# Attention and mixture-of-experts block on one core: VectorE work moved to ScalarE and GpSimd, expert weights trimmed to their rows, the final sums on GpSimd

### Which function is being tuned?

```python
q, k, v = Wq @ target + bq, Wk @ source + bk, Wv @ source + bv      # target = layernorm(x)
dot = mask * (q.T @ k / sqrt(8)) - (1 - mask) * 1e6                 # for each head
x = x + tanh(g_xattn) * (v @ (softmax(dot) * mask).T)
...
scores = sigmoid(xf @ gate_w.T)                                     # xf = layernorm(x), 1024 rows
group_scores = top_k(scores_for_choice of each group, 2).sum(-1)
topk_w = SCALE * chosen scores / their sum
y = sum over the 8 chosen experts of topk_w * ((silu(xf @ Wg.T) * (xf @ Wu.T)) @ Wd.T)
x = x + tanh(g_ffn) * (y + shared_expert(xf))
```

### What was edited?

- Normalisation of x, the mask on the source, the third bf16 part, the row scale, most of the slot sums and the weights of the chosen experts go from VectorE to GpSimd; the first two bf16 parts, the normalised rows h (now two buffers) and the copy of the maxima's transpose go to ScalarE. Biases and masks of the projections are now rank-one matmuls.
- The maxima are split before their transpose, on 128 x 32, instead of after it on 96 x 256; groups are chosen by a sort and a match instead of pairwise comparison; one comparison of 8 x 64 stands for eight accumulating ones.
- TensorE issues two units of scores and the projections of b + 2 ahead of the transposed scores of b. The scatter of b - 1 moves one period back, the zero fills of both tables stand ahead of the slot sums, and GpSimd's order of work is new.
- The down weights are stored as 128 rows and 48 rows instead of twice 88 rows padded to 128: 480 + 48 KB in two DMAs for a tile instead of 608 KB in one.
- The final sums of elements 0 to 6 are made by GpSimd, between its gathers, inside and after the tile loop; VectorE keeps element 7 and starts with each gathered part as it lands.

```diff
+            def load_expert(e, n):
+                sp.dma_start(W[:, n, 0:WN], wexp[bass.ds(e, 1), :, :].rearrange("a p n -> (a p) n")).then_inc(w_in[n], 16)
+                sp.dma_start(W[0:IR, n, WN:NP], wtail[bass.ds(e, 1), :, :].rearrange("a p n -> (a p) n")).then_inc(w_in[n], 16)
...
+            def inputs(b):
+                pool.wait_ge(S["src_in"], 16 * (b + 1))
+                pool.wait_ge(S["mask_in"], 16 * (b + 1))
+                if b:
+                    pool.wait_ge(S["v_proj"], b)
+                scale(xn[:, :], xall[:, b, :], mv1[:, b, 0:1], rsq[:, b:b + 1], ALU.subtract, ALU.mult)
+                mul(srcm[:, :], src[:, :], mrow[:, :], ALU.mult)
+                nc.gpsimd.tensor_copy(mk[:, :], mrow[0:1, :]).then_inc(S["xn_ready"], 1)
+            def last_part(b):
+                pool.wait_ge(S["p1_ready"], b + 1)
+                add(parts[:, :, 2, :], qkr[:, :, :], parts[:, :, 1, :], ALU.subtract).then_inc(S["split_ready"], 1)
+            def row_scale(b):
+                pool.wait_ge(S["mv2_ready"], b + 1)
+                chain.step(scale(ve2[:, :], mv2[:, 1:2], EPS, None, ALU.add))
+                chain.step(add(rs2[:, :], ve2[:, :], powc[:, 0:1], ALU.pow))
+                scale(nm2[:, :], mv2[:, 0:1], rs2[:, :], -1.0, ALU.mult, ALU.mult).then_inc(S["rs2_ready"], 1)
+            def slot_sums(b):
+                pool.wait_ge(S["counted"], b + 1)
+                if b:
+                    pool.wait_ge(S["match_ready"], b)
+                chain.step(scale(nbase[:, :], cums[:, :], -1.0, float(P), ALU.add, ALU.mult))
+                chain.step(add(nbase[:, :], nbase[:, :], lim[:, :], ALU.subtract))
+                chain.step(add(dif[:, :], nbase[:, :], base[:, :], ALU.subtract))
+                chain.step(mul(over[:, :], over[:, :], dif[:, :], ALU.mult))
+                chain.step(add(rank[:, :], rank[:, :], base[:, :], ALU.add))
+                chain.step(add(rank[:, :], rank[:, :], over[:, :], ALU.add))
+                mul(slot[:, :], rank[:, :], Mb[:, :], ALU.mult).then_inc(S["slot_ready"], 1)
+                mul(wsel[:, :], sc[:, :], Mb[:, :], ALU.mult)
+            def keep_tiles(b):
+                chain.step(mul(dif[:, :], dif[:, :], new[:, :], ALU.mult))
+                chain.step(add(base[:, :], base[:, :], dif[:, :], ALU.add))
+                chain.step(scale(newp[:, :], new[:, :], float(P), None, ALU.mult))
+                add(lim[:, :], lim[:, :], newp[:, :], ALU.add).then_inc(S["tables_kept"], 1)
+            def weights(b):
+                pool.wait_ge(S["match_ready"], b + 1)
+                chain.step(mul(match[:, :, :], match[:, :, :], wsel[:, :].unsqueeze(1).broadcast_to([P, TOP, E]), ALU.mult))
+                for n in (32, 16, 8, 4, 2):
+                    chain.step(add(match[:, :, 0:n], match[:, :, 0:n], match[:, :, n:2 * n], ALU.add))
+                chain.step(add(w8[:, :], match[:, :, 0], match[:, :, 1], ALU.add))
+                chain.step(add(wtmp[:, 0:4], w8[:, 0:4], w8[:, 4:8], ALU.add))
+                chain.step(add(wtmp[:, 0:2], wtmp[:, 0:2], wtmp[:, 2:4], ALU.add))
+                chain.step(add(wsum[:, :], wtmp[:, 0:1], wtmp[:, 1:2], ALU.add))
+                chain.step(scale(wsum[:, :], wsum[:, :], 1e-20, None, ALU.add))
+                chain.step(add(wsum[:, :], wsum[:, :], minus[:, :], ALU.pow))
+                scale(wall[:, b, :], w8[:, :], wsum[:, :], SCALE, ALU.mult, ALU.mult).then_inc(S["weights_ready"], 1)
+            def take_index(b):
+                pool.wait_ge(S["idx_ready"], b + 1)
+                pool.wait_ge(S["filled"], min(b + 1, B - 1) * FILL_SIGNAL + FILL_FIRST)
+                chain.step(add(slotp[:, :], slots8[:, :], zeros[:, 0:TOP], ALU.add))
+                if b:
+                    pool.wait_ge(S["scattered"], 16 * TOP * b)
+                chain.step(nc.gpsimd.tensor_copy(idx[:, :], slotp[:, :]))
+            def scatter(b, first, last):
+                for k in range(first, last):
+                    pool.indirect_dma_start(tok_rows, bass.IndirectOffsetOnAxis(idx[:, k:k + 1], 0), h[:, b % 2, :],
+                                            None).then_inc(S["scattered"], 16)
...
             for b in range(B):
-                fill_rows(b * FILL_ROWS + E + NBUF, FILL_ROWS)
-                tail(b)
+                if b >= 2:
+                    take_index(b - 2)
+                    scatter(b - 2, 0, 3)
+                if b:
+                    row_scale(b - 1)
+                if b >= 2:
+                    scatter(b - 2, 3, TOP)
+                    keep_tiles(b - 2)
+                if b + 2 < B:
+                    last_part(b + 2)
+                if b + 3 < B:
+                    inputs(b + 3)
+                if b >= 2:
+                    weights(b - 2)
+                if b:
+                    fill_rows(b * FILL_ROWS + E + NBUF, FILL_ROWS)
                 fill_results(b)
+                if b:
+                    slot_sums(b - 1)
+            take_index(B - 2)
+            scatter(B - 2, 0, 3)
+            row_scale(B - 1)
+            scatter(B - 2, 3, TOP)
+            keep_tiles(B - 2)
+            weights(B - 2)
+            slot_sums(B - 1)
+            take_index(B - 1)
+            scatter(B - 1, 0, TOP)
+            weights(B - 1)
...
+            def combine(b):
+                if b == 0:
+                    pool.wait_ge(S["ysh_ready"], B)
+                pool.wait_ge(yg_in[b], 16 * TOP)
+                rows = YG[:, b, :, :]
+                chain = Order(pool, S["added"])
+                chain.n = ADDS * b
+                chain.step(nc.gpsimd.tensor_tensor(rows, rows, wall[:, b, :].unsqueeze(2).broadcast_to([P, TOP, T]), ALU.mult))
+                for n in (4, 2, 1):
+                    chain.step(nc.gpsimd.tensor_tensor(rows[:, 0:n, :], rows[:, 0:n, :], rows[:, n:2 * n, :], ALU.add))
+                chain.step(nc.gpsimd.tensor_tensor(accp[:, :], rows[:, 0, :], ysh[:, b, :], ALU.add))
+                chain.step(nc.gpsimd.tensor_scalar(accp[:, :], accp[:, :], tg[:, 1:2], None, ALU.mult))
+                if b >= 2:
+                    pool.wait_ge(res_out[b % 2], 16 * (b // 2))
+                chain.step(nc.gpsimd.tensor_tensor(res[:, b % 2, :], accp[:, :], x1all[:, b, :], ALU.add))
+                pool.dma_start(out[b, :, :], res[:, b % 2, :]).then_inc(res_out[b % 2], 16)
             pool.wait_ge(S["stored_ready"], 1)
...
                     pool.indirect_dma_start(YG[:, b, k, :], None, ffn_rows,
-                                            bass.IndirectOffsetOnAxis(idxall[:, b, k:k + 1], 0)).then_inc(yg_in[b], 16)
+                                            bass.IndirectOffsetOnAxis(idxall[:, b, k:k + 1], 0)).then_inc(yg_last[k] if b == B - 1 else yg_in[b], 16)
+                if b:
+                    combine(b - 1)
...
+            def first_part(b):
+                act.wait_ge(S["qk_proj"], b + 1)
+                if b:
+                    act.wait_ge(S["parts_out"], 16 * b)
+                nc.scalar.activation(parts[:, :, 0, :], qkp, ACT.Copy).then_inc(S["p0_ready"], 1)
+            def second_part(b):
+                act.wait_ge(S["r1_ready"], b + 1)
+                nc.scalar.activation(parts[:, :, 1, :], qkr[:, :, :], ACT.Copy).then_inc(S["p1_ready"], 1)
+            def hidden(b):
+                act.wait_ge(S["rs2_ready"], b + 1)
+                if b >= 2:
+                    act.wait_ge(S["scattered"], 16 * TOP * (b - 1))
+                nc.scalar.activation(h[:, b % 2, :], x1all[:, b, :], ACT.Identity, bias=nm2[:, :], scale=rs2[:, :])\
+                    .then_inc(S["h_ready"], 1)
+            def max_rows(b):
+                act.wait_ge(S["mtp_ready"], b + 1)
+                if b:
+                    act.wait_ge(S["max_stacked"], 16 * PARTS * b)
+                nc.scalar.activation(mt[:, :], mtp, ACT.Copy).then_inc(S["mt_ready"], 1)
...
+            def first_rest(b):
+                dve.wait_ge(S["p0_ready"], b + 1)
+                if b:
+                    dve.wait_ge(S["split_ready"], b)
+                v.tensor_tensor(qkr[:, :, :], qkp, parts[:, :, 0, :], ALU.subtract).then_inc(S["r1_ready"], 1)
...
             def split_max(b):
...
+                dve.wait_ge(S["s_used"], UNITS_S * (b + 1))
+                if b:
+                    dve.wait_ge(S["mtp_ready"], b)
+                step(v.tensor_copy(mparts[:, :, 0, :], mx[:, :, :]))
+                step(v.tensor_tensor(mres[:, :, :], mx[:, :, :], mparts[:, :, 0, :], ALU.subtract))
+                step(v.tensor_copy(mparts[:, :, 1, :], mres[:, :, :]))
+                v.tensor_tensor(mparts[:, :, 2, :], mres[:, :, :], mparts[:, :, 1, :], ALU.subtract).then_inc(S["mparts_ready"], 1)
...
-                step(v.tensor_reduce(grank[:, :], cmp1[:, :, :], AX.X, ALU.add))
+                step(v.max(g8[:, :], gsum[:, :]))
+                step(v.tensor_copy(gtop[:, 0:TOPG], g8[:, 0:TOPG]))
+                step(v.match_replace(gleft[:, :], gtop[:, :], gsum[:, :], -3.0e38))
```

(147 more changed lines are left out.)

247 lines of the change are left out of this document (85 added, 162 removed).

### What did one profiled run look like?

One profiled execution on the slowest core, in us unless ns is written; L12 is line 12 of the kernel. 1 busy time (PEld: TensorE's weight loads), 2 busy tenths in 40 slices (PEclk: granted clock), 3 DMA queues, 4 the chain that ended last, 5 costly groups with the idle time before them and its releaser, 6 DMA issues.

```text
span 796.0 us, 9721 instructions
## 1 busy us (share of the span) xinstructions
PE 516.2 (65%) x2410; PEld 303.6 (38%) x2410; DVE 412.1 (52%) x1240; ACT 159.3 (20%) x364; POOL 178.5 (22%) x264
## 2 busy tenths in 40 slices
PE   0225193859574848476528959889888988888600
PEld 0111042425241414142213536556555655655300
DVE  7516152685868686858364513333333333333398
ACT  0000032323231323232311212222222222222100
POOL 0022000023141414050541500000034326042240
PEclk9999985655565666555557989999999999999955
DMA  3069613145455555450514549989999999999820
GB/s 95 28 146 389 189 37 61 36 89 216 80 215 91 202 104 205 85 211 2 212 53 158 185 171 284 281 278 278 291 324 324 304 307 336 321 302 307 302 79 26
DMA packets 70236, 151.28 MB, mean 190 GB/s; under 512 B 9777, under 2 KB 44594, under 8 KB 68922
## 3 DMA queue, kind: packets, MB, share of 16 engines
q1 hardware_dynamic: 53554, 99.06, 43.0%
q0 software_dynamic: 15504, 50.87, 16.8%
q10 hardware_dynamic: 1152, 1.05, 0.4%
HBM read 92.52 MB, written 58.23 MB: 189 GB/s over the span
## 4 chain that ended last, share of the span: by engine, by line
PE 35%; DVE 19%; DMA 18%; issue 14%; POOL 5%; SPq 4%; ACT 4%; DVEq 0%; POOLq 0%
PE ps L1060 11%; DMA XR<-tok_rows 11%; PE pt L1075 6%; DVE acc L859 4%; DVE mx L604 3%; PE pav L930 3%; POOL tok_rows L402 3%; ACT XT L478 3%; PE pt L916 3%; DMA YG<-mt 3%; PE pj L1053 2%; PE ps L896 2%; DMA parts_d<-parts 2%; PE pj L877 2%; DMA ffn_rows<-zeros 1%
## 5 line engine op out<-in xcount | busy, mean ns | idle before, releaser
L1060 PE MATMUL ps<-W,XT 128*128 128x352 f32 x356 | 129.8, 487 | 20.3 <-ACT XT L478 19.9
L604 DVE TENSOR_REDUCE mx<-ps 128x2 f32<-128x512 f32 x128 | 85.5, 687 | 84.8 <-PE ps L896 81.9
L453 ACT ACTIVATE PT<-pt 128x512 f32<-128x512 f32 x128 | 74.8, 597 | 244.7 <-PE pt L916 243.8
L916 PE MATMUL pt<-YG 79*128 79x256 bf16 x256 | 69.5, 374 | 65.3 <-DMA YG<-mt 63.0
L824 DVE TENSOR_TENSOR INT<-SIL,ps 128x176 f32<-128x176 f32 x89 | 30.1, 338 | 155.9 <-ACT SIL L483 155.9
L896 PE MATMUL ps<-YG 76*128 76x256 bf16 x256 | 69.4, 370 | 35.3 <-DVE mx L604 35.2
L1075 PE MATMUL pt<-W,INTT 88*128 88x256 f32 x352 | 90.5, 378 | 0.0
L1060 PEld LDWEIGHTS ps<-W,XT 128*128 128x128 f32 x356 | 60.8, 190 | 60.7 <-ACT XT L478 38.9
L1075 PEld LDWEIGHTS pt<-W,INTT 88*128 88x128 f32 x352 | 66.7, 189 | 23.5
L402 POOL DMA_INDIRECT tok_rows<-h,idx x64 | 62.8, 981 | 19.4 <-issue 16.8
L421 POOL DMA_INDIRECT YG<-ffn_rows,idxall x64 | 61.6, 962 | 19.3 <-issue 17.1
(11 more groups left out here) (162 smaller groups left out, 577.8 us busy)
## 6 DMA issues: line engine op xcount, KB each, us to landing
W<-wexp_dram SPq DMA_DIRECT2D x92, 608.0 KB, 5.2
tok_rows<-zeros POOLq DMA_DIRECT2D x33, 512.0 KB, 7.5
ffn_rows<-zeros POOLq DMA_DIRECT2D x32, 512.0 KB, 4.8
XR<-tok_rows SPq DMA_DIRECT2D x92, 128.0 KB, 5.0
ffn_rows<-YR SPq DMA_DIRECT2D x88, 128.0 KB, 4.8
YG<-parts_d SPq DMA_DIRECT2D x72, 64.0 KB
YG<-parts_d SPq DMA_DIRECT2D x24, 192.0 KB
parts_d<-parts SPq DMA_DIRECT2D x8, 384.0 KB, 2.6
```

The source lines that it names most:

```text
L453: nc.scalar.activation(PT[:, hp % QUAD, s, :, :], pt[:, n % 2, :].rearrange("p (h t) -> p h t", h=2), ACT.Exp).then_inc(S["probs_ready"], 1)
L604: v.tensor_reduce(mx[:, tt, 2 * u:2 * u + 2], ps[:, n % 2, :].rearrange("p (h s) -> p h s", h=2), AX.X, ALU.max).then_inc(S["s_used"], 1)
L916: last = mm(pt[:, n % 2, a * T:(a + 1) * T], Kst[:, b % AHEAD, head, s * P:(s + 1) * P], Qst[:, b % AHEAD, head, :], start=True, stop=True)
L1060: last = mm(ps[:, n % 2, 0:2 * I], XT[:, n % 2, k, :], W[:, n % NBUF, k * 2 * I:(k + 1) * 2 * I], start=(k == 0), stop=(k == KF - 1))
```

### What were the times without the change?

| what | us |
|---|---|
| time, median of 3 runs | 796.63 (796.57 to 800.45) |
| profiled execution | 797.89, its span 796.0 |
| VectorE busy | 412.1 (52%) |
| TensorE matmuls busy | 516.2 (65%) |
| ScalarE busy | 159.3 (20%) |
| GpSimd busy | 178.5 (22%) |
| data moved | 151.28 MB, mean 190 GB/s |

### What did the forecast say?

It took each stage as bound by busy engines: TensorE in attention once VectorE is relieved, DMA in the tile loop, the last gather at the end. Savings 42 + 6 + 6 + 16 = 70 us take 796.6 to 727 us, range 700 to 759.

### Faster or slower?

The kernel now needs 4.3% more time.

The kernel after the change takes 834.62 us (834.27 to 834.90) against 798.54 us for the kernel before beside it: the ratio is 1.0429, 95% interval 1.038 to 1.0478. It is slower by 4.3%; its profiled execution has a span of 832.8 us.

A forecast was written before the change was run, and what follows sets the result against it.

The forecast's parts named there:

- VectorE's work falls by about 11 us a period: Attention half: about 11 us less VectorE work a period, about 3 us left of its 9.8 us stretch alone.
- TensorE's 30 us then set the pace, at about 34 us a period: Attention half: TensorE's busy time sets the period, 40.2 to about 34 us; 42 us saved with first and last periods.
- 6 us between the stages: Between attention and tile loop: fill issued ahead of the last slots cuts the 10.9 us wait, saving 6 us.
- 80 KB less a tile give 6 us: Tile loop, DMA 97% busy: 80 of 864 KB a tile go, with some waits for rows, saving 6 us.
- 16 us at the end: End: last gather, GpSimd's sums of element 6 (10 us) and a store end at about 779, saving 16 us.
- The slower way that was named: GpSimd's wide operations several times slower: period about 42 us, final sums late, about 815 us; slower given 0.04.

### Why was the prediction wrong?

The prediction was 727 us, from 796.6, with a range of 700 to 759; the measured time is 834.6, slower by 4.3%. The main cause is the attention half, +42 us: GpSimd's new list of work stands in a ring with the loads and the stack. With the third part back on VectorE and the next source loaded ahead of the stack, and all else of the change kept, the kernel took 795.4 us, 39 less, and its attention half ended at 406.3 us instead of 446.2 (404.1 in the old kernel). The second cause is the 48-row matmul in each tile, +17 us: the old kernel with nothing but the new weight layout took 815.2 us, 2.0% (1.5 to 2.4) more than the old kernel, and its loop was 292.7 us long, as in the changed kernel.

Step by step:

- **VectorE's work falls by about 11 us a period.** Right in direction, over-sized: over five whole periods it fell from 28.1 to 19.8 us a period, by 8.3. (A stretch of 40 us shows 28.7 and 17.2, but the periods had grown to nearly 50 us.)
- **TensorE's 30 us then set the pace, at about 34 us a period.** This step failed. It took the time that engines are busy for the limit and never followed an element around. Each period the three bf16 parts of an element's queries and keys must be made, stored to DRAM, and loaded back as the stack before its scores can start, and the next source comes behind that in the same queue. In the old kernel projection to stored parts took 15.4 us (178.93 to 194.29). In the new one it took 25 us (192.56 to 217.59), 2.9 more than before in the projection, whose matmuls for the biases had no term in the prediction, and 6.1 between the second part, ready at 210.2, and the third, begun at 216.3 behind scatters on GpSimd. Then GpSimd waited some 20 us for the source with weights, fills and slot sums still to do. The period became 49.6 us on average, where it had been 41.0. Even with both links cut (the third part on VectorE, the source's load ahead of the stack) it was 39.6 us in the last three periods and not 34. Storing the parts, restacking them, the first scores with the next projection behind them, and the new parts make a ring of 39.4 us by themselves, 12.2 of them the landing of the last piece of the stack. TensorE's busy time did not set the period, and it had itself risen from 27.4 to 31.6 us a period.
- **The start of the attention half** had no term. The first value products come at 114.4 instead of 105.6 us. Each of the two leading projections took 11.3 us to its stored parts (32.54 to 43.82) where it took 5.6 (30.02 to 35.65). In the first of them the projection took 7.5 us instead of 4.6, and the first part began only when the values V were made and staged, 7.9 us after the projection's start instead of 2.2; making the three parts took 3.3 us (3.4 in the old kernel, bias and mask included). The two projections ended 14.9 us later (74.5 instead of 59.6), and the way from there to the first value products was 6.1 us shorter.
- **6 us between the stages.** Right in direction and under-sized: 11.8 us. The zero fills now stand ahead of the last scatters: the chain of waits into the loop ended with 10.9 us for a fill that landed at 464.1, and now ends with the last scatter and 5.9 us for its landing.
- **80 KB less a tile give 6 us.** Failed: the loop became 17.1 us longer. The cost of the new row counts had no term. A change between 128 and 48 rows holds the weight load back by 0.33 us, in both directions, and a tile takes 3.34 instead of 3.01 us; with 80 zero rows added, so that both matmuls have 128 rows, the step was 3.01 us again and the kernel 12 us faster. And no gain from fewer bytes was seen: the old kernel with 64 KB less in each tile, in two loads, and its 88-row matmuls kept was 0.5% slower. What the second load cost there was not measured, so the worth of the bytes alone stays open. The Trainium skill says in "TensorEngine Tiling (Array Packing)", Key Properties, that changing the tiling mode drains TensorE, and lists under Tiling Modes one of 64 rows, which 48 rows fit and 88 don't; the gaps of 0.33 us agree with that, but no run here shows in which mode a matmul runs.
- **16 us at the end.** Right in kind, over-sized: 10.6 us. GpSimd's sums of the last element but one took 11 us, near the 10 estimated; from the issue of the store behind them to the end of the span it was 8.5 us, where the prediction had left about 2.
- **The slower way that was named**, GpSimd several times slower, so that its work outlasts TensorE's, did not come about. GpSimd's subtraction on 512 columns took 1.16 us and VectorE's 0.69, and GpSimd was busy 20.6 us of a period of 49.6. The order of its list cost the time, not its length: with only that one subtraction taken off it and the source loaded earlier, it did the rest with 11 us to spare in a period.

What stays open: how much of the last 6.5 us in the loop with fewer bytes belongs to the second load of each tile, how much of the 8.8 us at the start to the bias matmuls, and whether the projection issued ahead of the first scores would break the ring that is left; none of these was run alone.

### What carries over to other kernels?

Before work is moved to an idle engine, follow one element around the whole pipeline and add up the ring, DMA landings and the in-order queues of every engine on the way included; an engine that is busy half of the time can still hold everything up if the one short operation that others wait for stands last in its list, or if its list begins with a wait for a load. Put operations that others wait for ahead of long issues such as scatters, and loads of the next element ahead of bulk transfers in the same queue. Before padding is trimmed, check by the step time that bytes are what is waited for, and look at the gaps before the weight loads when the row counts of neighbouring matmuls change: here 48 beside 128 cost, 88 beside 128 did not.

### What did the hardware show that was not expected?

- A stream of fp32 matmuls at the full clock lost 0.33 us a tile from two changes between 128 and 48 rows; 88 rows beside 128 lost nothing. In the projections of the attention half, which change between 128 rows and 1 row, the weight loads wait 0.65 us behind matmuls of 256 columns and 0.23 us behind matmuls of 128 columns.
- VectorE's weighted sums, which read two operands from SBUF, stretched while GpSimd multiplied 2048 elements a partition. The operations on the tile acc in the changed kernel, ns min/median/max:

```profile
L927 DVE SCALAR_TENSOR_TENSOR acc<-YG,wall,acc x7: 484/486/4534, 807.2 to 819.3; 128x256 f32<-128x256 f32 x7
```

  Its last three, from the timeline:

```profile
812.28 8.42 DVE L927 SCALAR_TENSOR_TENSOR acc<-YG,wall,acc 128x256 f32<-128x256 f32 x3 [0.84 <-DMA YG<-ffn_rows,idxall]
```

  The last three of seven took 8.4 us together instead of 1.5, one of them 4534 ns instead of 484, beside GpSimd's multiplication of 3.6 us from 812.9 and its additions behind it. The copies and products of the tile loop, which read PSUM, kept 424 and 338 ns beside the same GpSimd work. The Trainium skill's "GPSIMD Engine Reference", Specifications, names this contention for VectorE operations with two SBUF inputs; the trace agrees, with the 4534 ns.
